# Expert outputs scattered to token order by a table of token numbers, in a two-layer kernel on eight cores

**Profiler page.** The page is one execution under the profiler, slowest core; times in us unless marked ns, Lnnn a source line. Parts: engine busy times, 40 slices in busy tenths (PEclk is TensorE's granted clock), DMA queues, the critical chain, the costliest instruction groups (busy, mean ns, idle before and its releaser), DMA issues. The chain is left out here.

```text
span 391.1 us, 5488 instructions; the slowest of 8 cores (385.2 to 391.1 us)
## 1 busy us (share of the span) xinstructions
PE 338.8 (87%) x1928; PEld 205.9 (53%) x1928; DVE 284.9 (73%) x453; ACT 152.5 (39%) x303; POOL 69.4 (18%) x75
## 2 busy tenths in 40 slices
PE   0795748999999988999999580899899999998996
PEld 0522213666666656666666360464444447776675
DVE  3899979999788996899994677499974342194112
ACT  1354443222222221222223540553775562547751
POOL 3372650000001220223510054310000000300000
PEclk9999887999999998999999956699999999999999
DMA  6997779899999999992007821000000000000001
GB/s 150 268 263 256 172 153 235 213 259 313 270 303 297 291 312 317 317 280 74 15 14 259 278 62 60 0 2 1 2 0 3 0 2 0 2 0 2 3 2 55
DMA packets 20860, 53.80 MB, mean 138 GB/s; under 512 B 7184, under 2 KB 11952, under 8 KB 19168
## 3 DMA queue, kind: packets, MB, share of 16 engines
q1 hardware_dynamic: 17616, 42.09, 39.2%
q0 software_dynamic: 2784, 11.02, 8.9%
q10 hardware_dynamic: 432, 0.34, 0.3%
HBM read 54.08 MB, written 6.03 MB: 154 GB/s over the span
## 5 line engine op out<-in xcount | busy, mean ns | idle before, releaser
L1101 PE MATMUL b_bank<-b_up_w,b_xgT 128*128 128x384 f32 (+2 forms) x300 | 80.6, 416 | 0.6 <-ACT b_xgT L898 0.6
L1101 PEld LDWEIGHTS b_bank<-b_up_w,b_xgT 128*128 128x128 f32 x300 | 52.6, 191 | 31.7 <-issue 13.5
L1134 PE MATMUL b_bank<-b_down_w,b_work 128*128 128x256 f32 x180 | 48.7, 400 | 1.2 <-ACT b_work L889 1.2
L1685 ACT ACTIVATE b_prob<-b_bank 128x384 f32<-128x384 f32 (+1 forms) x72 | 35.4, 542 | 14.5 <-PE b_bank L1867 14.3
L882 ACT ACTIVATE b_work<-b_bank 128x384 f32<-128x384 f32 (+1 forms) x30 | 13.9, 464 | 66.7 <-PE b_bank L1101 65.0
L712 DVE TENSOR_TENSOR_SCAN b_fwd<-consts,b_kv 128x512 f32<-128x512 f32 x32 | 38.8, 1213 | 0.0
L714 DVE TENSOR_TENSOR_SCAN b_bwd<-b_kv,consts 128x511 f32<-128x511 f32 x32 | 38.3, 1196 | 0.0
L1134 PEld LDWEIGHTS b_bank<-b_down_w,b_work 128*128 128x128 f32 x180 | 31.1, 192 | 10.3 <-issue 5.8
L1764 PE MATMUL b_bank<-b_xh,ffn 128*128 128x512 f16 x96 | 30.4, 379 | 0.0
L1863 PE MATMUL b_bank<-b_qT,b_kz 96*128 96x192 f16 (+4 forms) x128 | 27.3, 273 | 2.2 <-ACT b_prob L1685 2.0
L1019 PE MATMUL b_bank<-b_work 128*128 128x512 f16 x66 | 19.6, 455 | 10.9 <-ACT consts L929 7.5
(11 more groups left out here) (256 smaller groups left out, 563.5 us busy)
## 6 DMA issues: line engine op xcount, KB each, us to landing
b_up_w<-in_ffn_up SPq DMA_DIRECT2D x8, 1408.0 KB, 13.8
b_v_rep<-scratch_v SPq DMA_DIRECT2D x128, 64.0 KB
b_down_w<-in_ffn_down SPq DMA_DIRECT2D x8, 768.0 KB, 14.7
b_v_rep<-in_ffn_up SPq DMA_DIRECT2D x4, 768.0 KB, 5.3
b_xg<-scratch_xg SPq DMA_DIRECT2D x15, 128.0 KB
scratch_yg<-b_work SPq DMA_DIRECT2D x15, 128.0 KB
scratch_xg<-b_bwd SPq DMA_DIRECT2D x1, 1536.0 KB, 12.3
ffn<-in_ffn_down SPq DMA_DIRECT2D x1, 1536.0 KB
```

The costliest lines, as they stand in the source:

```text
L1101: ins = pe.matmul(ps[:, to:to + size], xgT[:, j % 2, c], up_w[:, j % NW, c, first:first + size], start=c == 0, stop=c == C2 - 1)
L1134: ins = pe.matmul(bank[6][:, 0:D], hidT[0:size, j % 2, m], down_w[0:size, j % NW, m], start=m == 0, stop=m == HT0 - 1)
L1685: act.activation(prob[i % 2][:, heads[0]:heads[0] + len(heads), 0:width], src, ACT.Exp, scale=0.25).then_inc(s["exp_out"], 1)
```

**Starting point.**

| what | value |
| --- | --- |
| median of 3 runs (lowest to highest) | 395.31 us (394.13 to 398.04) |
| profiled execution, its time / span of its slowest core | 392.81 / 391.1 us |
| busy in the span | TensorE 338.8, VectorE 284.9, ScalarE 152.5, GpSimd 69.4 us |
| granted TensorE clock, 226 to 230 / 230 to 234 us | 0.50 / 0.52 |
| gather of 128 rows on GpSimd (L510) | 1052 ns mean, 8 of them |
| subtraction for a low half (L823) | 1755 ns mean |
| step product on VectorE (L689) | 507 ns mean, 30 of them |

**Task.**

```python
# mixer: decayed outer products k v^T scanned forwards and backwards, read by r
y = (y_f + y_b) * sigmoid(dx @ gate_w + gate_b)
yn = (y - mean(y)) / sqrt(var(y) + eps) * ln_w + ln_b      # per head of 64
mixer_out = (yn * g) @ Wo
# experts
scores = xt @ Wg.T
topk_scores, topk_idx = top_k(scores, 2)
y_e = (silu(xt @ W1[e].T) * (xt @ W2[e].T)) @ W3[e].T      # 704 hidden units
out = sum over the 2 chosen experts of topk_score * y_e
```

**Change tried.** The output of a job is scattered to its place in token order: row 2 * token + choice of `yt_dram`. For that, each slot's row number is scattered into `id_dram` (prefilled with a number that is out of bounds, so that empty slots write nothing) and read back as `y_row`. The gathers become four plain loads. Further: the normalized tokens that are scattered lie in `kv[:, 1]` instead of `r`; the staging buffer lies in an unused part of `work`, and the weight pieces are loaded and split at steps 20 to 29; the loads of tokens are issued by ScalarE and the fetches of spare jobs' weights alternate with the scatters on GpSimd; the root of the head variances and ScalarE's part of the last weight pieces leave the loop's last steps; sums of expert outputs come ahead of the residual; the root of layer 1's first normalization goes from GpSimd's power to a reciprocal and ScalarE's root; and TensorE gets filler matmuls (`spin`) in the tail. The diff, cut:

```diff
-        FFN1_STEPS = [SCAN_STEPS, SCAN_STEPS + 1]
+        FFN1_LOADS, FFN1_STEPS = [20, 22, 25, 27], [23, 26, 28, 29]
...
-        xn_tok = r.rearrange("p c t -> p (c t)").rearrange("p (t n) -> p t n", n=D)
+        xn_tok = kv[:, 1].rearrange("p j t -> p (j t)").rearrange("p (t n) -> p t n", n=D)
...
-        stage1 = v_rep[:].rearrange("p i j t -> p (i j t)").rearrange("p (s n) -> p s n", s=2)
+        used_work = 4 * GATE + 2 * HT0 * P + 2 * D
+        stage1 = work[:, used_work:used_work + 2 * MT1 * P].rearrange("p (s n) -> p s n", s=2)
...
+            sp.dma_start(id_dram.rearrange("(p n) d -> p (n d)", n=NJ), y_row[:]).then_inc(xg_zeroed, 16)
...
-            def store_y(j):
-                sp.wait_ge(y_copied, j + 1)
-                sp.dma_start(yg_dram[j * P:(j + 1) * P, :], ysb[:, j % 2]).then_inc(y_stored[j % 2], 16)
...
+            for t in range(TT):
+                sp.dma_start(ysel[:, t].rearrange("p k d -> p (k d)"),
+                             yt_dram.rearrange("(t p k) d -> t p (k d)", p=P, k=2)[t]).then_inc(gathered[t], 16)
...
+            def scatter_ids():
+                pool.wait_ge(zeroed, 13)
+                for n in range(2 * TT):
+                    pool.indirect_dma_start(out=id_dram, out_offset=bass.IndirectOffsetOnAxis(slot_id[:, n:n + 1], 0),
+                                            in_=ids[:, n:n + 1], in_offset=None).then_inc(ids_out, 16)
...
-                for t in range(TT):
-                    for k in range(2):
-                        pool.indirect_dma_start(
-                            out=ysel[:, k, t], out_offset=None, in_=yg_dram,
-                            in_offset=bass.IndirectOffsetOnAxis(slot_id[:, k * TT + t:k * TT + t + 1], 0))\
-                            .then_inc(gathered[t], 16)
+            def scatter_y(j):
+                pool.wait_ge(y_copied, j + 1)
+                pool.wait_ge(y_row_in, 16)
+                pool.indirect_dma_start(
+                    out=yt_dram, out_offset=bass.IndirectOffsetOnAxis(y_row[:, j:j + 1], 0), in_=ysb[:, j % 2],
+                    in_offset=None, bounds_check=2 * T - 1, oob_is_err=False).then_inc(y_stored[j % 2], 16)
...
-            for j in range(E0, NJ):
-                gather_weights(j)
-            gather_outputs()
-
-            pool.wait_ge(var_made, 4)
-            pool.tensor_tensor(rstd[:, 0:TT - 1], var[:, 0:TT - 1], minus_half[:, 0:TT - 1], ALU.pow)
+            scatter_ids()
+            for j in range(NJ):
+                fetch_up(j + 4)
+                fetch_down(j + 3)
+                scatter_y(j)
...
+                if n == 1:
+                    dve.wait_ge(scattered, 16 * 2 * TT)
...
                 if s == SCAN_STEPS:
                     gate_y(1)
-                    low_ffn1(0)
-            low_ffn1(1)
+                if s in FFN1_STEPS:
+                    low_ffn1(FFN1_STEPS.index(s))
...
-            low_ffn1(2)
             for c in range(C2):
                 gate_heads(c)
-            low_ffn1(3)
-            residual()
             for t in range(TT):
                 combine(0, t)
                 combine(1, t)
-                dve.wait_ge(combined, 2 * t + 2)
+            for t in range(TT):
+                residual(t)
                 own.add(dve.bn_stats(stats[:, t], x_tok[:, t]))
...
-                if what == "r" and c == 0:
-                    act.wait_ge(scattered, 16 * 2 * TT)
...
+                if s == 3:
+                    act.wait_ge(ids_out, 16 * 2 * TT)
+                    act.dma_start(y_row[:], id_dram.rearrange("(j p) d -> p (j d)", p=P),
+                                  allow_slow_non_contiguous=True).then_inc(y_row_in, 16)
...
-            pe.wait_ge(unit_out, NU)
             turn_tokens(0)
...
+            def spin(ps, times):
+                for _ in range(times):
+                    pe.matmul(ps, ident[:], wo0[:].rearrange("p c n -> p (c n)"), start=True, stop=True)
+
+            pe.wait_ge(prod_made, STEPS)
+            spin(bank[0][:], 4)
             for c in range(C2):
                 turn_back(c)
-            pe.wait_ge(prod_made, STEPS)
             for c in range(C2):
                 mixer_out(c)
+            spin(bank[5][:], 3)
+            pe.wait_ge(combined, 2 * TT)
+            spin(bank[5][:], 2)
```

More of the change, by code:

```diff
@@ L115, in build, with layer_zero @@
         keep.update(layer_one_views(keep))
-        xg_dram, yg_dram = (nc.dram_tensor(name, [NJ * P, D], F32, kind="Internal").ap() for name in ("scratch_xg", "scratch_yg"))
-        layer_zero(nc, a, v_dram, xg_dram, yg_dram, keep)
+        xg_dram = nc.dram_tensor("scratch_xg", [NJ * P, D], F32, kind="Internal").ap()
+        id_dram = nc.dram_tensor("scratch_id", [NJ * P, 1], U32, kind="Internal").ap()
+        yt_dram = nc.dram_tensor("scratch_yt", [2 * T, D], F32, kind="Internal").ap()
+        layer_zero(nc, a, v_dram, xg_dram, id_dram, yt_dram, keep)
         layer_one(nc, a, keep, out)
-def layer_zero(nc, a, v_dram, xg_dram, yg_dram, keep):
+def layer_zero(nc, a, v_dram, xg_dram, id_dram, yt_dram, keep):
     with ExitStack() as ctx:
@@ L220, in layer_zero @@
         xg = sb("xg", [P, 3, D])
+        y_row = sb("y_row", [P, NJ], U32)
+        ids = sb("ids", [P, 2 * TT], U32)
         xgT = sb("xgT", [P, 2, C2, P])
@@ L236, in layer_zero @@
         y_sq = tw[:].rearrange("p (n d) -> p n d", d=K)
-        ysel = fwd[:].rearrange("p i j t -> p (i j t)").rearrange("p (k t d) -> p k t d", k=2, d=D)
+        ysel = fwd[:].rearrange("p i j t -> p (i j t)").rearrange("p (t k d) -> p t k d", k=2, d=D)
         def pair_of(high, low, c):
@@ L270, in layer_zero @@
         tw_h, tw_l = (part_of(g[:, 1], n * T, T) for n in range(2))
-        stage1 = v_rep[:].rearrange("p i j t -> p (i j t)").rearrange("p (s n) -> p s n", s=2)
+        used_work = 4 * GATE + 2 * HT0 * P + 2 * D
+        stage1 = work[:, used_work:used_work + 2 * MT1 * P].rearrange("p (s n) -> p s n", s=2)
         FFN1 = [(a["ffn1_up"][:, n, c], keep["up_h"][:, n, c], keep["up_l"][:, n, c]) for n in range(2) for c in range(C2)]
-        assert stage1.shape[2] == MT1 * P
+        assert used_work + 2 * MT1 * P <= 7680
         vecs_in, mixer_in, late_in = (sem(n) for n in ("vecs_in", "mixer_in", "late_in"))
@@ L285, in layer_zero @@
         route_in, xg_zeroed, routed, scattered = (sem(n) for n in ("route_in", "xg_zeroed", "routed", "scattered"))
+        ids_out, y_row_in = sem("ids_out"), sem("y_row_in")
         xg_in = [sem(f"xg_in{n}") for n in range(3)]
@@ L351, in _ @@
             sp.dma_start(xg_rows[:, whole * VQ * T:NJ * D], empty[:, 0:NJ * D - whole * VQ * T]).then_inc(xg_zeroed, 16)
+            sp.wait_ge(zeroed, 11)
+            sp.dma_start(id_dram.rearrange("(p n) d -> p (n d)", n=NJ), y_row[:]).then_inc(xg_zeroed, 16)
             sp.dma_start(key_sum_in[:], a["c_key_sum"]).then_inc(late_in, 16)
@@ L391, in load_ffn1 @@
             def load_ffn1(i):
-                if i == 0:
-                    sp.wait_ge(kv_made, NG)
                 if i >= 2:
@@ L416, in _ @@
             for s in range(STEPS + 2):
-                j, odd = divmod(s + 7, 2)
-                if odd == 0 and 3 < j < NJ:
-                    load_tokens(j)
                 for n in range(VR, NG):
@@ L428, in _ @@
                     load_down(j)
[L429 to L434, removed]
+                if s in FFN1_LOADS:
+                    load_ffn1(FFN1_LOADS.index(s))
                 if s == 15:
@@ L438, in _ @@
                     load_consts1()
-                if s in FFN1_STEPS:
-                    load_ffn1(2 + FFN1_STEPS.index(s))
+            sp.wait_ge(y_ps, NG)
+            for n in range(2):
+                sp.wait_ge(y_stored[n], 16 * len(range(n, NJ, 2)))
+            for t in range(TT):
+                sp.dma_start(ysel[:, t].rearrange("p k d -> p (k d)"),
+                             yt_dram.rearrange("(t p k) d -> t p (k d)", p=P, k=2)[t]).then_inc(gathered[t], 16)
             sp.wait_ge(consts1_in, 16 * (len(CONSTS1) + 1))
@@ L450, in _ @@
             pool.memset(ones8[:], 1.0).then_inc(zeroed, 1)
+            pool.memset(y_row[:].bitcast(F32), 1.0).then_inc(zeroed, 1)
             pool.iota(e_base[:], [[0, TT], [P, E0]], base=0, channel_multiplier=0,
@@ L458, in _ @@
                       allow_small_or_imprecise_dtypes=True).then_inc(zeroed, 1)
-            pool.wait_ge(zeroed, 10)
+            pool.wait_ge(zeroed, 11)
             pool.affine_select(earlier[:], ones[:], [[1, P]], ALU.is_gt, 0.0, base=0, channel_multiplier=-1)\
                 .then_inc(zeroed, 1)
+            pool.iota(ids[:], [[1, 2], [2 * P, TT]], base=0, channel_multiplier=2).then_inc(zeroed, 1)
             pool.wait_ge(var_made, 1)
@@ L483, in scatter_tokens @@
                 pool.wait_ge(xn_made, TT)
-                pool.wait_ge(xg_zeroed, 16 * 2)
+                pool.wait_ge(xg_zeroed, 16 * 3)
                 for t in range(TT):
@@ L488, in scatter_tokens, with fetch_up @@
```

(59 more changed lines are left out.)

**After the run.** Slower: a run takes 4.7% more time than it did.

The changed kernel takes 413.6 us (median of 6 runs, 411.67 to 435.98) against 394.72 us before (392.21 to 398.04): a ratio of 1.047 with a 95% interval of 1.042 to 1.052, so about 19 us slower. The slowest core of the profiled execution spans 413.6 us; the cores lie between 396.2 and 413.6 us, where before they lay between 385.2 and 391.1 us.

A forecast was written before the change was run, and what follows sets the result against it. The prediction took the loop to be nearly bound by VectorE, with waits in the handover and tail to be saved: 395.3 - 2 (handover, after the loop's give-back) - 4 (tail) = about 389 us, range 384 to 394.

The forecast's parts named there:

- eight small scatters and one read of single words: In the expert loop: writing and reading the table of token numbers was to be hidden behind the loop.
- Handover and loop: Entry to the expert loop and the loop: TensorE starts 4 us earlier, the loop takes some back, 2 us gained.
- the wait of 4.36 us for the token scatter: Handover: the copy of r waits on a shared buffer; with separate buffers, r and g fit into that wait.
- The 2.5 us allowed for loading the tokens: Handover: allowance after the scatter lands at about 57.5, so that TensorE could start at about 60.
- the two subtractions of 1.76 us: Weight subtractions moving from the tail into the loop, where VectorE is nearly full; the 2 us gain is counted after them.
- The tail: After the loop, up to the normalization behind the barrier: it starts near 240 instead of 244.16, 4 us gained.
- The strongest rival: Loop bound by VectorE, table read and GpSimd scatters stall ScalarE's copies some 5 us more: 400 us; chance of slower 0.09.
- the 3.5 us that it set for the subtractions: Within the strongest rival: cost of the two weight subtractions in a loop already bound by VectorE.

**Why the prediction was wrong.**

**What failed.** The forecast was 389 us, in a range of 384 to 394 us, and it came out at 413.6 us. It said of the table of token numbers that its "eight small scatters and one read of single words" are "hidden behind the loop". That step failed, and it is the main cause of the measured outcome: with the table alone taken out, and the row numbers made in place, the kernel took 387.55 us, a ratio to the kernel before of 0.984 (0.977 to 0.991) against 1.047 with the table. The table costs 0.063 of 394 us, some 25 us. By the ratios, its scatters alone make 0.043 (17 us, from 0.984 to 1.027), its read alone 0.016 (6 us, to 1.000, from two runs that lie 3 and 9 us over the kernel without a table), and the 0.004 left for both together and for the real row numbers are less than the intervals.

**Why the scatters aren't hidden.** They were taken for 1024 words on an engine that nobody waits for. But in the first stretch of the loop, 60 to 90 us, the transfer engines are nearly full: their share was 0.94 before. With the scatters they stay as busy (0.94) and move 129 GB/s from 64 to 88 us, where without the table they move 293 GB/s, so that the tokens of the next job, asked for at 64.66 us on the slowest core, land 23 us later and TensorE waits for them, 11 to 18 us in sum on every core when only the scatters were left in. What makes them dear is neither their number (1024 rows of 512 bytes in their place: 387.2 us) nor the 4 bytes of each (single words 512 bytes apart: 388.1 us): it is that the words of neighbouring slots lie side by side in 7.5 KB of DRAM. The section "Specifications" of the Trainium skill's page "DMA: Bandwidth & Descriptors" puts the bound for full rate at 512 bytes and says that a smaller transfer becomes a read, a change and a write. The run with the spread words had such small writes too and lost nothing, so the measurement decides: here smallness alone is not what costs.

**Why the read isn't hidden.** On the slowest core its 1920 single words were issued at 97.4 us and the first output scatter could begin at 128.7 us. Outputs have two buffers, so ScalarE's third output copy waited 16.6 us, and in ScalarE's order the copy of the next tokens stands behind it: TensorE waited 12.4 us. In the changed kernel a core pays by when its table comes: on the two cores where the first output scatter started 13 us after the read was issued, TensorE had no such wait, and they span 396.2 and 399.3 us; on the six where it took 17 to 31 us, TensorE waited 4.3 to 12.4 us, and they span 404.6 to 413.6 us. With the read alone, and no scatters of words, it was 12 to 25 us, and three cores lost 8.5 to 9.8 us and one 3.2 us; as 128 runs of 60 bytes it was 11 to 14 us, and the kernel was back at 388.6 us. The section "Rules for kernel authors" of the Trainium skill's "DMA: Bandwidth & Descriptors" says that a last dimension that isn't contiguous becomes one descriptor for each element. The trace agrees: ScalarE's queue has 3952 packets with this read, 2160 with the read in 128 runs and 2016 without a read.

**The terms of the sum, without the table.** The rest of the forecast nearly holds in its sum, since 387.55 us lies 1.5 us from 389 us, but not in its terms, so that it comes this near is in part luck. Handover and loop were to bring 2 us. The tokens were turned 5.0 us earlier on core 7, but only 0.2 us earlier on core 2 and 0.4 us later on core 0: the wait of 4.36 us for the token scatter was that of core 7, and core 2 had waited 0.53 us. The 2.5 us allowed for loading the tokens were 2.4 us on core 7 and 3.8 us on core 2, from request to turn. Then the loop, from there to the last expert matmul, took 161.2 instead of 157.0 us on core 2 and 161.8 instead of 158.0 us on core 7. So it gave back 4 us, about as much as the two subtractions of 1.76 us that moved into it. TensorE waited 3.1 and 3.3 us there for VectorE's scans, where it had waited 1.7 us on core 2 and not at all on core 7, and VectorE was busy for 28.5 to 30 of 30 us up to 180 us on core 2; that the subtractions are the cause is likely and not shown, as no run took them out. Up to the end of the loop core 7 gains 1.2 us and core 2 loses 4.0 us. The tail was to bring 4 us and brought 6.5 us on core 7 (22.1 to 15.6 us) and 7.9 us on core 2: it was under-sized. In the tail the clock was 1.00, that is 2.4 GHz, with the filler matmuls in TensorE's gaps, and the projections took 3.7 instead of 6.24 us. Before, it was at 0.50 to 0.52, after TensorE had stood idle for 3.6 us; core 7 before:

```profile
225.69 1.97 PE L1167 MATMUL b_bank<-ident,b_xnT 128*128 128x128 f32 x8 [3.62 <-DVE b_xnT L759]
```

No run left the fillers out, so how much of the tail's gain is theirs is not measured.

**The strongest rival** of the forecast gave 400 us: a loop bound by VectorE, with the read and the scatters stalling ScalarE's copies by 5 us. Its direction was right: ScalarE's copy did stall, by 16.6 us, and the loop did give back about the 3.5 us that it set for the subtractions. But it held the larger part, the slow transfers behind the scattered words, for no cost at all.

**What stays open.** What on the way to DRAM makes neighbouring words slow isn't shown, nor whether it is the distance between them or that all of them lie in 7.5 KB, nor at what distance the effect ends: 4 bytes and 512 bytes were tried. Why the read takes 12 us on some cores and up to 25 us on others isn't either; that it waits among the other transfers is likely, but no run took those away. The remedies weren't put together in one kernel with real row numbers, so what the change would bring with a table that is both spread and read in runs is not measured.

**What to carry to other kernels.**

A small transfer beside a full DMA system need not be free: price it by what the others lose, which its own row does not show (here 0.7% of the engines' time for words that more than halved the rate of all). Try single numbers at places far apart or padded to rows (512 bytes did here, either way), and lay a table out so that each partition reads one run. And follow each new producer to the shallowest buffer behind it: here a table that came late filled two output buffers, stopped an engine that works in order, and so reached TensorE, which has nothing to do with the table.

**What was not expected of the hardware.**

1024 words of 4 bytes, scattered side by side into 7.5 KB of DRAM, held the transfers of the slowest core to 129 GB/s from 64 to 88 us; the same words 512 bytes apart left 275 GB/s, and rows of 512 bytes left 287 GB/s, against 293 GB/s with no scatter at all. Over all eight cores it was 124 to 146 GB/s side by side, 257 to 288 GB/s apart, 252 to 305 GB/s as rows and 272 to 300 GB/s without them. The engines' busy share doesn't tell these apart: the queue of the large loads shows 92.1% in the slow case and 92.0% in the free one.
